# Transposes ahead of the scores, and their copies ahead of the maximum, in each step of a row of attention units

### What does this kernel compute?

```python
# layer 1; layer 2 is alike, with an additive mask and no group_prob
q = _split_heads(query @ wq_k + wq_b, H)
k = _split_heads(key_in @ wk_k + wk_b, H)
v = _split_heads(value @ wv_k + wv_b, H)
logits = jnp.einsum('bhqd,bhkd->bhqk', q, k) / jnp.sqrt(jnp.asarray(dh, q.dtype))
neg = (1.0 - mask.astype(q.dtype)) * -1000000000.0
logits = logits + neg[:, None, :, :]
attn = jax.nn.softmax(logits, axis=-1)
attn = attn * group_prob[:, None, :, :]
out = jnp.einsum('bhqk,bhkd->bhqd', attn, v)
```

### What was edited?

In each step of the row, TensorE's three transposes (of step s - 2) are put ahead of the scores of step s instead of behind them, and VectorE's copies of those transposes ahead of the maximum of step s. ScalarE, GpSimd and the DMA queues are as before, and so is the order of the ring's jobs.

```diff
                     for s in range(NS + TAIL):
+                        if 0 <= s - LAG < NS:
+                            for k in range(3):
+                                turn(s - LAG, k)
                         if s < NS:
                             scores(s)
                         if s == 0:
                             pe.wait_ge(ready, 1)
-                        if 0 <= s - LAG < NS:
-                            for k in range(3):
-                                turn(s - LAG, k)
                         for name in extras[s]:
...
                     for s in range(NS + TAIL):
                         n, h_ = divmod(s, H)
+                        if 0 <= s - LAG < NS:
+                            turned(s - LAG)
                         if s < NS:
                             masked(s)
-                        if 0 <= s - LAG < NS:
-                            turned(s - LAG)
                         for what, u in extras[s]:
```

### Where does the old version spend its time?

The page is one execution under the profiler, slowest core; times in us unless marked ns, Lnnn a source line. Parts: engine busy times, 40 slices in busy tenths (PEclk is TensorE's granted clock), DMA queues, the critical chain, the costliest instruction groups (busy, mean ns, idle before and its releaser), DMA issues. The chain is left out here.

```text
span 2049.5 us, 39646 instructions
## 1 busy us (share of the span) xinstructions
PE 1828.5 (89%) x14976; PEld 1296.7 (63%) x14976; DVE 1522.5 (74%) x2913; ACT 1216.8 (59%) x2016; POOL 956.0 (47%) x946
## 2 busy tenths in 40 slices
PE   3289999999999998679999999899999989688758
PEld 3246666666666665357888877777777778544544
DVE  3378878788787875677888878899999878555345
ACT  0166566666666563257777867678788868422312
POOL 1148668576676765246777756743333330000000
PEclk7599999999999999779999989999999999789979
DMA  1311000000100000576555544444444435033622
GB/s 54 78 30 30 15 15 15 15 15 16 30 15 15 1 1 1 139 98 154 132 131 139 138 88 114 115 114 103 109 104 102 104 97 123 2 107 86 162 75 84
DMA packets 86120, 152.03 MB, mean 74 GB/s; under 512 B 26696, under 2 KB 62808, under 8 KB 81196
## 3 DMA queue, kind: packets, MB, share of 16 engines
q1 hardware_dynamic: 81606, 130.49, 25.9%
q10 hardware_dynamic: 4326, 19.02, 3.7%
HBM read 121.58 MB, written 27.91 MB: 73 GB/s over the span
## 5 line engine op out<-in xcount | busy, mean ns | idle before, releaser
L1053 DVE CUSTOM_DVE_ANT_0 attn_prob<-attn_score,heads_bias 100x1444 f32<-100x1444 f32 x256 | 424.4, 1658 | 112.4 <-PE attn_score L847 109.5
L976 ACT ACTIVATE attn_prob<-attn_prob,attn_nmax 100x1444 f32<-100x1444 f32 x256 | 383.9, 1500 | 108.1 <-DVE attn_nmax L1053 99.9
L1371 POOL TENSOR_TENSOR attn_acc<-attn_acc,attn_z 121x400 f32<-121x400 f32 (+2 forms) x352 | 366.4, 1041 | 66.8 <-ACT attn_z L1535 19.7
L857 PEld LDWEIGHTS attn_ring<-k_ident,attn_prob 100*121 100x121 f32 (+1 forms) x3072 | 371.6, 189 | 26.8 <-issue 3.3
L857 PE MATMUL attn_ring<-k_ident,attn_prob 100*121 100x100 f32 (+1 forms) x3072 | 371.1, 271 | 0.6
L1528 ACT ACTIVATE attn_z<-attn_score,attn_bias 121x400 f32<-121x400 f32 (+2 forms) x416 | 246.4, 593 | 205.9 <-PE attn_score L1409 203.1
L1409 PE MATMUL attn_score<-attn_Q,attn_kT 128*121 128x400 f32 (+2 forms) x832 | 349.3, 503 | 3.4 <-DVE attn_rm L1597 3.2
L1420 PE MATMUL attn_av<-attn_z,attn_V 121*128 121x400 f32 (+2 forms) x832 | 351.7, 508 | 0.0
L1597 DVE SCALAR_TENSOR_TENSOR attn_rm<-attn_score,attn_bias,attn_rm 121x400 f32<-121x400 f32 (+2 forms) x384 | 242.2, 631 | 124.5 <-ACT attn_z L1528 121.7
L969 ACT COPY attn_pT<-attn_ring 121x400 f32<-121x400 f32 x428 | 207.5, 490 | 101.9 <-PE attn_ring L857 90.2
L788 POOL TENSOR_TENSOR attn_pT<-attn_pT,heads_GT 121x400 f32<-121x400 f32 x201 | 206.2, 1041 | 129.3 <-ACT attn_pT L969 128.6
(11 more groups left out here) (417 smaller groups left out, 2414.4 us busy)
## 6 DMA issues: line engine op xcount, KB each, us to landing
heads_stack<-keyparts SPq DMA_DIRECT2D x192, 270.8 KB
keyparts<-heads_kparts SPq DMA_DIRECT2D x16, 1083.0 KB, 5.7
ffn_G<-gates SPq DMA_DIRECT2D x64, 200.0 KB, 3.5
heads_keys<-ctxT ACTq DMA_DIRECT2D x14, 722.0 KB, 10.4
ctxT<-attn_ctxT SPq DMA_DIRECT2D x8, 722.0 KB, 3.3
attn_kT<-ctxT SPq DMA_DIRECT2D x8, 722.0 KB, 9.9
attn_ctx<-in_ctx SPq DMA_DIRECT2D x8, 665.5 KB
attn_V<-in_ctx SPq DMA_DIRECT2D x8, 665.5 KB
```

The costliest lines, as they stand in the source:

```text
L857: i_ = nc.tensor.transpose(ps[0:kc, x * T:(x + 1) * T], prob[:, s % NP, c0:c0 + kc], ident[0:T, 0:T])
L976: nc.scalar.activation(p, p, ACT.Exp, bias=nmax[:, n % 2, h_:h_ + 1], scale=-1.0, accum_out=den[:, n % 2, h_:h_ + 1]).then_inc(prob_ready, 1)
L1053: v.tensor_tensor_reduce(prob[:, s % NP, :], s_ps[0:T, 0:S2], bias[n % 2][:], 1.0, FLT_MAX, ALU.add, ALU.min, nmax[:, n % 2, h_:h_ + 1]).t ...
L1371: nc.gpsimd.tensor_tensor(a[0:kc, :], a[0:kc, :], zz[0:kc, c, :], ALU.add).then_inc(summed, 1)
```

### How long did it take before?

| | before |
|---|---|
| median of 3 runs | 2049.07 us |
| the profiled execution: time, span | 2051.22 us, 2049.5 us |
| TensorE matmuls, busy | 1828.5 us (89%) |
| VectorE, busy | 1522.5 us (74%) |
| ScalarE, busy | 1216.8 us (59%) |
| GpSimd, busy | 956.0 us (47%) |
| first to last scores of the row (from the start of the span) | 884.3 to 1749.7 us |

### Faster or slower?

Run time went up by 4.0%.

The changed kernel is slower: 2128.07 us (median of 4 runs, 2126.15 to 2132.43) against 2048.44 us (4 runs of the kernel before on the same chip), a ratio of 1.0399 with a 95% interval of 1.0375 to 1.0423. The profiled execution has a span of 2124.9 us. The row of 256 steps, from its first scores to its last, takes 941.7 us (882.97 to 1824.64) where it took 864.9 us (884.30 to 1749.23): 76.7 us more, all of the difference.

A forecast was written before the change was run, and what follows sets the result against it. It took TensorE, nearly always busy in the row of 256 steps, as the bound; stalls of 27, 16 and 8 us sum to plus 51 us, less 10 us for earlier copies, giving 2090 us, range 2052 to 2125.

The forecast's parts named there:

- the rival cause: Experiments' theory B: VectorE's copies ahead of the maximum make the maximum late, and ScalarE starves; no chance given.
- Plain steps: Steps without an extra job in the 256-step row: the loop scores, maximum, scores is as long as TensorE's own work.
- transposes which catch up with their exponential: TensorE's transposes in the 256-step row, now earlier: 0.2 us each in some 40 steps, 8 us.
- The banks of the last step's extra job: Extra job needs a bank ScalarE empties behind the exponential: 0.9 us stall, about twice in each of 15 units, 27 us.
- the sum: Row of 256 steps: bank stalls 27, feed-forward 16 and transposes 8 us, plus 51 us, before 10 us taken off.
- the feed-forward jobs: Jobs waiting for ScalarE's copy of the job before, two a token row, 8 times: 0.9 us or little more each, 16 us.
- The gain taken off: Earlier copies and divisions give back part of the 17 us that scores wait for the maximum: 10 us off.

### Why was the prediction wrong?

**Main cause.** The change is slower because the extra jobs of a step (keys, group matrix, reciprocals, feed-forward products) now follow the scores on TensorE directly, 1.27 us earlier than with the transposes in between, while the banks and data that they wait for are freed by ScalarE behind an exponential, which ends 4.2 to 4.3 us after its scores in the middle step of both kernels. TensorE waits for them, and behind the longest waits it runs at the lower of its two clock levels. With ScalarE's extra copies put ahead of the exponential, and nothing else altered, the time fell from 2128.07 to 2082.45 us; with the extra jobs put 0.74 us later on TensorE, and ScalarE as it was, it fell to 2086.83 us. VectorE's maximum, the rival cause, is not late: it starts 0.93 us after its scores in the middle step, 0.96 us before the change. About 35 us of the row remain with all of those copies first, and only part of them is accounted for.

**Direction and mechanism: right; the size was not.** The forecast was slower, for this reason, with 0.80, but at 2090 us (2052 to 2125); measured were 2128.07 us, above the range. The row of 256 steps grew by 76.7 us, where 41 us were forecast. Of the 36 us in between, 18 lie in the feed-forward, 9 in the other extra jobs and 9 in a gain that hardly came.

**Plain steps: right.** The prediction held that scores, maximum, scores and TensorE's own work are equally long (2.68 us), so that nothing could be gained there, and that transposes which catch up with their exponential cost 8 us. Plain steps went to 2.70 us, and together became 7.6 us longer; the weight loads of the transposes waited 45 times for an exponential, which they never did before.

**The banks of the last step's extra job: mechanism right, its size a quarter short.** Two waits of 0.9 us in a unit were to cost 27 us. In most units there are two, at the keys in head 1 and in head 3 (the reciprocals, or the query product Q in front of them), of 0.7 us each. TensorE comes to the bank 4.1 us after the earlier scores, not 4.0, and the bank is free after 4.8 us, not 4.9. That the first figure came close is in part luck: the key product, put at 0.56 us, is two matmuls and takes 0.97 us (1.00 us in the trace of before), and the work around it overlaps more than the sum had it. The group matrix in head 11 waits as well, 0.9 us (1.54 us from scores to job, 0.62 us without a wait); it was not in the sum, and adds 6.8 us. Keys, group matrix and reciprocals together cost 36.0 us.

**The step that failed: "the feed-forward jobs ... cost another 0.9 us or a little more each, 16 us".** The feed-forward steps cost 34.4 us. The sum counted two jobs a token row that wait for ScalarE's copy of the job before, which fits the second product U and the down projection F; the steps of these alone grew by 17.0 and 5.9 us. ScalarE's copy of the job before was priced like any other; for U it is a Silu, and in front of it stands a table load of 1.28 us, since the exponential uses another table. TensorE waited up to 1.97 us for it, in a step where it had waited 0.44 us, and 8.7 us over the eight steps where it had waited 2.2 us; most of the rest of the 17.0 us is work at the lower clock, at which these steps spent 24 us, 1.3 us before. These loads stand in the trace of before as well (8 of 1.28 us ahead of the Silus), but not among the rows that the sum was made from. The Trainium skill (ScalarE: Activation LUTs, "What ACT_TABLE_LOAD costs") gives a switch about 1283 ns for the load and about 1380 ns more for a drain: the load agrees with the trace's 1.28 us, but no drain shows here, where the load begins 0.02 us after the instruction before it ends, and the Silu 0.02 us after the load. The step with T and S (the transposes of two sets of normalised tokens, both in head 13), which was not in the sum, has a like cost: the second of the two and the next transposes wait for ScalarE's copies (0.95 and 0.69 us in unit 10), and it grew by 14.4 us over nine steps. The first product, A, added 1.4 us, and H, the transposes of the products, became 4.3 us shorter.

**What was left out: the clock.** In these steps long waits of TensorE were followed by the lower level of the granted clock, and the work behind them took nearly twice as long (12 transposes 2.75 us for 1.41). In the stretch with feed-forward the mean granted clock went from 0.97 to 0.93. The row ran 98 us at the lower level, 56 us before, which makes up to some 21 of the 77 us. That is an estimate, and it overlaps with the sums above.

**The gain taken off: hardly there.** 10 us were to come back from earlier copies. Scores wait 6.8 us for the maximum instead of 57.6 us (weight loads and matmuls together, which overlap), but TensorE now waits elsewhere. Only the steps with H (4.3 us, counted above) and those with the value and output products (1.2 us) became shorter, and no run shows that they owe it to the earlier copies.

### What carries over to other kernels?

When a block of work is moved ahead in one engine's program, everything that stood behind it moves ahead too, in relation to the other engines: move, with it, the work of each engine that frees what the followers need, or find in the rows how long the followers' slack was. Here VectorE's copies were moved along, and without that the time was 2347.26 us; ScalarE's copies of the extra jobs were not, and that was the larger part of the loss. Slack is counted per step and from the starts, with all that stands between on the freeing engine (an exponential, a table load); and an engine whose wait has grown in the list of waits may in part have an old wait under another name (here 96.4 of ScalarE's 208.6 us).

### What did the runs show of the hardware?

In unit 10 of the changed kernel, waits of TensorE of 0.95, 0.69 and 1.97 us within three steps were followed by value products at the lower clock (1.23 us instead of 0.72), and the transposes behind them took 2.75 us instead of 1.51. In the units without feed-forward, with waits of 0.7 to 0.9 us, the clock stayed at its upper level: from 896 to 1202 us of the changed kernel the granted clock was 1.00.
